# The last seven taps of half a banded filter taken from TensorE and done by four other units

**Trace summary.** How to read it: one execution, slowest core, us unless ns; L and a number is a source line. 1 busy time by engine, 2 the same in 40 slices (tenths; PEclk the granted TensorE clock), 3 DMA queues, 4 the chain that set the end, 5 groups by cost and what they waited for, 6 DMA issues and landing times.

```text
span 104.4 us, 3269 instructions
## 1 busy us (share of the span) xinstructions
PE 98.0 (94%) x1302; PEld 91.0 (87%) x1302; DVE 87.3 (84%) x181; ACT 66.8 (64%) x140; POOL 61.6 (59%) x104
## 2 busy tenths in 40 slices
PE   6947999999999999999999999999999999999980
PEld 6934779797788989898989999999999999999970
DVE  0659999899999989782956899999977999998960
ACT  5157249745979798888744044447988899995000
POOL 7925755568988988678792700000445489999100
DMA  2899811299998609993000000000000005376895
GB/s 53 259 352 251 225 39 30 55 361 312 275 154 126 103 6 162 168 140 77 0 0 6 0 6 6 0 6 6 0 6 6 0 0 193 133 255 223 269 340 203
DMA packets 29394, 12.55 MB, mean 120 GB/s; under 512 B 19440, under 2 KB 29380, under 8 KB 29380
## 3 DMA queue, kind: packets, MB, share of 16 engines
q1 hardware_dynamic: 29380, 12.35, 46.1%
HBM read 8.02 MB, written 4.33 MB: 118 GB/s over the span
## 4 chain that ended last, share of the span: by engine, by line
PE 74%; DVE 10%; DMA 4%; ACT 4%; POOL 2%; issue 2%; SPq 1%; POOLq 0%
PE xT_ps L783 10%; PE y_ps L783 10%; PE o_ps L712 6%; PE o_ps L713 6%; PE pT_ps L688 5%; PE pT_ps L696 4%; PE pT_ps L689 4%; PE xT_ps L678 4%; DMA W<-in_L_attn_W_dram 4%; DVE stats L469 3%; PE pT_ps L796 2%; PE pT_ps L804 2%; PE pT_ps L798 2%; PE o_ps L798 2%; PE xT_ps L798 2%
## 5 line engine op out<-in xcount | busy, mean ns | idle before, releaser
L305 POOL TENSOR_TENSOR lo<-p,hi 128x512 fp32r<-128x512 f32 x14 | 18.2, 1324 | 19.5 <-ACT hi L440 19.4
L299 POOL TENSOR_TENSOR x<-x,ffn 128x512 f32<-128x512 f32 x16 | 20.3, 1292 | 3.2 <-ACT ffn L362 3.2
L517 DVE STREAM_TRANSPOSE p<-pT_ps 128x512 f32<-128x512 f32 x16 | 17.1, 1106 | 4.7 <-PE pT_ps L696 4.7
L611 DVE STREAM_TRANSPOSE p<-T 128x512 f32<-128x512 f32 x16 | 16.9, 1092 | 0.0
L712 PE MATMUL o_ps<-wT,hi 128*128 128x256 f32 x64 | 16.4, 291 | 0.0
L330 ACT ACTIVATE xn<-x,shift,rstd 128x256 f32<-128x256 f32 x26 | 13.7, 591 | 3.9 <-POOL shift L282 3.9
L713 PE MATMUL o_ps<-wT,lo 128*128 128x256 f32 x64 | 15.7, 283 | 0.0
L469 DVE BATCH_NORM_STATS2 stats<-x 128x6 f32<-128x256 f32 x32 | 11.3, 405 | 3.5 <-DMA x<-n_L_attn_input_data_dram 3.5
L688 PE MATMUL pT_ps<-hi,W1h 128*128 128x512 f32 x32 | 12.8, 402 | 0.8 <-ACT hi L355 0.8
L264 POOL MEMSET T<- 128x768 f32 x16 | 11.2, 742 | 3.8 <-DVE xn L529 3.8
L689 PE MATMUL pT_ps<-hi,W1l 128*128 128x512 f32 x32 | 12.6, 395 | 0.0
(11 more groups left out here) (100 smaller groups left out, 208.9 us busy)
## 6 DMA issues: line engine op xcount, KB each, us to landing
out_dram<-x SPq DMA_DIRECT2D x15, 256.0 KB, 2.5
x<-n_L_attn_input_data_dram SPq DMA_DIRECT2D x7, 512.0 KB, 6.3
T<-padded_taps SPq DMA_DIRECT2D x16, 128.0 KB
x<-n_L_attn_input_data_dram SPq DMA_DIRECT2D x2, 256.0 KB, 2.9
W<-in_L_attn_W_dram SPq DMA_DIRECT2D x2, 256.0 KB, 4.2
ffn<-in_L_ffn_weight_dram SPq DMA_DIRECT2D x1, 256.0 KB, 4.5
W1out<-in_W1out_dram SPq DMA_DIRECT2D x1, 256.0 KB, 7.9
out_dram<-x SPq DMA_DIRECT2D x2, 128.0 KB, 2.2
```

The source lines that it names most:

```text
L299: nc.gpsimd.tensor_tensor(at, at, ffn[u][:, :].rearrange("p (t c) -> p t c", t=2), ALU.add).then_inc(ffn_added[u], 1)
L305: nc.gpsimd.tensor_tensor(ylo[h][k % PAIRS][:, :], yT[h][:, k * N:(k + 1) * N], yhi[h][k % PAIRS][:, :].bitcast(f32), ALU.subtract).then_i ...
L517: V.transpose(dst.rearrange("p r b n -> p (b n) r"), pT_ps[h][:, :].rearrange("p (n i) -> p n i", i=L)[:, :, ::-1]).then_inc(p_done[h], 1)
L611: V.transpose(yT[h][:, k * N:(k + 1) * N].rearrange("p (n i) -> p n i", i=L), src).then_inc(turned[h], 1)
```

**Starting point.**

| what | before |
|---|---|
| median of 3 runs | 106.13 us (106.10 to 106.27) |
| the profiled execution's own time | 106.17 us |
| its span in the profile | 104.4 us |
| granted TensorE clock | 1.0 of full speed |
| TensorE matmul busy | 98.0 us (94%) |
| VectorE busy | 87.3 us (84%) |
| ScalarE busy | 66.8 us (64%) |
| GpSimd busy | 61.6 us (59%) |
| chain that ended last | TensorE 74%, VectorE 10%, DMA 4%, ScalarE 4% |

**Task.**

```python
xn = _layernorm(x, axis=-1)
# attention branch; memory_weights has 41 rows, so M = 40 taps
p = jnp.matmul(xn, W1) + bias1
band = ...            # per channel: 40 taps over the current and the 39 rows before
cs = jnp.cumsum(p, axis=1)
band_sum = cs - jnp.pad(cs, ((0, 0), (M, 0), (0, 0)))[:, :t]
p = band + memory_weights[0] * (cs[:, -1:] - band_sum)
attn = jnp.matmul(p, W2) + bias2
# feed-forward branch, weights in {-1, 0, 1}
ffn = jnp.einsum('bsd,od->bso', xn, w_ternary * alpha) + bias
out = x + attn + ffn
```

**Change tried.** For the first channel half, `T` holds and the filter uses two lags; the third lag's seven taps (`LATE` is 7) are done elsewhere. ScalarE copies the last seven columns of each block of 32 out of the projection's PSUM bank (`keep_ends`), and the next chunk's projection into that bank waits for it. Four DMAs for each batch reorder these columns (`move_ends`). VectorE multiplies them by the taps and adds them up in seven steps for each batch (`late_taps`). GpSimd adds the sums to the first seven rows of each block of `yT` (`add_late`), and ScalarE's `y_high` of that half waits for it.

GpSimd adds the bias row for chunks 0 to 4, which VectorE did before. Chunk 3 is normalised half by ScalarE and half by VectorE, and its transposes follow tile by tile. From chunk 2 on `project_high` finishes one output half before the other.

```diff
+    LAGS_OF = [LAGS - 1, LAGS]
+    POOL_BIASES = 5
...
+            def move_ends(b):
+                sp.wait_ge(ends_done, (b + 1) * CPB)
+                for r in range(2):
+                    for c in range(2):
+                        sp.dma_start(ends_out[c * H + r:(c + 1) * H:2, b, LEAD:, :], ends[r * H + c:(r + 1) * H:2, b, :, :]
+                                     ).then_inc(ends_moved[b], 16)
+
             for h in range(KH):
+                if h == 1:
+                    move_ends(0)
                 sp.wait_ge(T_zeroed, (h + 1) * L // GS)
                 for q in range(Q):
-                    for lag, rows in enumerate((L, L, LATE)):
+                    for lag, rows in enumerate((L, L, LATE)[:LAGS_OF[h]]):
...
+            move_ends(1)
...
+            def add_late(k):
+
+                pool.wait_ge(turned[0], k + 1)
+                pool.wait_ge(late_step, (k // CPB + 1) * LATE)
+                n = N // L
+                at = yT[0][:, k * N:(k + 1) * N].rearrange("p (n i) -> p n i", i=L)[:, :, 0:LATE]
+                nc.gpsimd.tensor_tensor(at, at, late[:, k // CPB, (k % CPB) * n:(k % CPB + 1) * n, :], ALU.add
+                                        ).then_inc(late_added, 1)
+
+            def add_biases(k):
+
+                for u in range(2):
+                    pool.wait_ge(ffn_added[u], k + 1)
+                    at = x[:, chunk_tiles(k, 2 * u, 2), :]
+                    nc.gpsimd.tensor_tensor(at, at, biasrow[:, :].unsqueeze(1).to_broadcast([P, 2, D]),
+                                            ALU.add).then_inc(biases_by_pool, 1)
+
             for k in range(CHUNKS):
...
+                if k >= CHUNKS // 2 and k < CHUNKS - 1:
+                    pool.wait_ge(biasrow_done, 1)
+                    add_biases(k - CHUNKS // 2)
+            for k in range(CHUNKS // 2 - 1, POOL_BIASES):
+                add_biases(k)
+            add_late(0)
             for h, k in HALVES:
+                if h == 0 and k + 1 < CHUNKS:
+                    add_late(k + 1)
                 if h == 0 or k >= BY_DVE:
                     y_low(h, k)
...
+            def keep_ends(k):
+
+                act.wait_ge(p_done[0], k + 1)
+                n = N // L
+                nc.scalar.activation(ends[:, k // CPB, (k % CPB) * n:(k % CPB + 1) * n, :],
+                                     pT_ps[0][:, :].rearrange("p (n i) -> p n i", i=L)[:, :, L - LATE:], ACT.Copy
+                                     ).then_inc(ends_done, 1)
...
                 x_high(k + 1)
-                if k + 2 < CHUNKS:
+                keep_ends(k)
+                if k + 2 == FIRST:
+                    normalise_first(k + 2, k % 2)
+                elif k + 2 < CHUNKS:
                     normalise(k + 2, k % 2)
...
-                act.wait_ge(turned[h], k + 1)
+                act.wait_ge(turned[1] if h else late_added, k + 1)
...
+            def late_taps(b, steps):
+
+                for e in steps:
+                    if e == 0:
+                        V.tensor_scalar(ends_out[:, b, 0:LEAD, :], ones[:, 0:LEAD * LATE].rearrange("p (n i) -> p n i", i=LATE),
+                                        sums[:, 0, C_B1:C_B1 + 1], -1.0, ALU.mult, ALU.mult).then_inc(ends_padded, 1)
+                        dve.wait_ge(ends_padded, b + 1)
+                        dve.wait_ge(ends_moved[b], 16 * 4)
+                        V.tensor_scalar(late[:, b, :, :], ends_out[:, b, 0:NB, :], sums[:, 0, LATE - 1:LATE], None,
+                                        ALU.mult).then_inc(late_step, 1)
+                    else:
+                        dve.wait_ge(late_step, b * LATE + e)
+                        V.scalar_tensor_tensor(late[:, b, :, 0:LATE - e], ends_out[:, b, 0:NB, e:],
+                                               sums[:, 0, LATE - 1 - e:LATE - e], late[:, b, :, 0:LATE - e],
+                                               ALU.mult, ALU.add).then_inc(late_step, 1)
+
             for k in range(1, CHUNKS - 2):
                 first_phase(k, k % 2)
+            late_taps(0, range(3))
 
             first_phase(CHUNKS - 2, 0, more=1)
+            late_taps(0, range(3, LATE))
...
+            late_taps(1, range(LATE))
             dve.wait_ge(biasrow_done, 1)
-            for k in range(CHUNKS):
+            for k in range(POOL_BIASES, CHUNKS):
                 add_biases(k)
...
-                for d in range(KH):
-                    pe.wait_ge(hi_done[d], k + 1)
-                    for h in halves:
+                for a in range(KH):
+                    for c in halves:
+                        h, d = (a, c) if k >= 2 else (c, a)
+                        if h == halves[0]:
+                            pe.wait_ge(hi_done[d], k + 1)
                         if d == 0:
                             pe.wait_ge(p_done[h], k)
+                        if d == 0 and h == 0:
+                            pe.wait_ge(ends_done, k)
...
-            filter_tiles(0, SETS * SET)
+            pe.wait_ge(T_loaded[0], 16 * Q * LAGS_OF[0])
+            for S in range(SETS // KH):
+                filter_set(S)
+            pe.wait_ge(p_done[1], CHUNKS)
+            pe.wait_ge(T_loaded[1], 16 * Q * LAGS_OF[1])
+            for S in range(SETS // KH, SETS):
+                filter_set(S)
```

More of the change, by code:

```diff
@@ L56, in fsmn_ternary_layer @@
     SETS = G // 2 // SLOTS
-    SET = SLOTS * LAGS * 4
+    LAGS_OF = [LAGS - 1, LAGS]
+    POOL_BIASES = 5
     LATE = TAPS - 1 - L
@@ L67, in fsmn_ternary_layer @@
     assert TAPS - 1 + L - 1 < LAGS * L
-    C_SUM, C_MW0, C_B1, C_Y = 0, 1, 2, 3
+    C_SUM, C_MW0, C_B1, C_Y = LATE, LATE + 1, LATE + 2, LATE + 3
     EPS = 1e-5
@@ L113, in fsmn_ternary_layer @@
         ones = sb("ones", [P, P])
-        tapsum = sb("tapsum", [TAPS + 2, TAPS + C_Y])
+        tapsum = sb("tapsum", [TAPS + 2, TAPS - LATE + C_Y])
         mw = sb("mw", [TAPS + 2, D])
@@ L131, in fsmn_ternary_layer @@
         b1rep = sb("b1rep", [P, G])
+        ends = sb("ends", [P, B, NB, LATE])
+        ends_out = sb("ends_out", [P, B, LEAD + NB, LATE])
+        late = sb("late", [P, B, NB, LATE])
         W1out = sb("W1out", [P, KH, D])
@@ L183, in fsmn_ternary_layer @@
         consty_done = sem("consty_done")
-        biasrow_done, biases_added = sem("biasrow_done"), sem("biases_added")
+        biasrow_done, biases_added, biases_by_pool = sem("biasrow_done"), sem("biases_added"), sem("biases_by_pool")
+        ends_done, ends_moved = sem("ends_done"), [sem(f"ends_moved{b}") for b in range(B)]
+        ends_padded, late_step, late_added = sem("ends_padded"), sem("late_step"), sem("late_added")
         y_mm, y_done = sem("y_mm"), sem("y_done")
@@ L263, in clear_T @@
                 for i in pieces:
-                    nc.gpsimd.memset(T[:, i * GS:(i + 1) * GS, :, :, :], 0.0).then_inc(T_zeroed, 1)
+                    lags = LAGS_OF[i * GS // L]
+                    nc.gpsimd.memset(T[:, i * GS:(i + 1) * GS, 0:lags, :, :], 0.0).then_inc(T_zeroed, 1)
             def newton(k):
@@ L383, in _ @@
             normalise_first(1, 1)
+            keep_ends(0)
             act.wait_ge(taps_mm, 1)
@@ L415, in _ @@
                 first_phase(k)
+            keep_ends(CHUNKS - 1)
             act.wait_ge(W2_loaded, 16)
@@ L584, in first_phase @@
                     x_low(k + 1)
+                if k + 2 == FIRST:
+                    normalise_rest(k + 2, j)
+            def late_taps(b, steps):
[12 more added lines that the diff above has]
+                                               ALU.mult, ALU.add).then_inc(late_step, 1)
+            dve.wait_ge(taps_done, 2)
             for k in range(1, CHUNKS - 2):
                 first_phase(k, k % 2)
+            late_taps(0, range(3))
             first_phase(CHUNKS - 2, 0, more=1)
+            late_taps(0, range(3, LATE))
             V.tensor_reduce(xsum[:, :, :], xsums[:, :, :].rearrange("p h (b k) -> p h b k", b=B),
@@ L630, in finish @@
                 dve.wait_ge(o_mm[u], CHUNKS + k + 1)
-                dve.wait_ge(biases_added, 2 * k + u + 1)
+                if k < POOL_BIASES:
+                    dve.wait_ge(biases_by_pool, 2 * k + u + 1)
+                else:
+                    dve.wait_ge(biases_added, 2 * (k - POOL_BIASES) + u + 1)
                 at = x[:, chunk_tiles(k, 2 * u, 2), :]
@@ L663, in _ @@
                 dve.wait_ge(o_mm[1], 2 * CHUNKS + t)
-                dve.wait_ge(biases_added, 2 * CHUNKS)
+                dve.wait_ge(biases_added, 2 * (CHUNKS - POOL_BIASES))
                 at = x[:, TILES - 2 + t, :]
@@ L673, in transposes @@
             def transposes(k, j):
-                pe.wait_ge(xn_done, k - FIRST + 1)
+                pe.wait_ge(xn_done, k - FIRST)
                 for h in range(KH):
@@ L752, in _ @@
                 last = mm(y_ps[0][:, KH * TAPS + h * C_Y:KH * TAPS + (h + 1) * C_Y], mwout[:, h * P:(h + 1) * P],
-                          tapsum[:, TAPS:TAPS + C_Y], start=True, stop=True)
```

(22 more changed lines are left out.)

**Estimate beforehand.** TensorE was taken to bound the kernel where the change acts. From 106.1 us, 3.5 us saved in the filter and 0.4 us added gave 103.0 us, range 102.3 to 104.3 us.

**Effect.** Slower: a run takes 7.1% more time than it did.

The changed kernel takes 113.97 us (113.42 to 115.59, six executions) against 106.2 us before: 1.071 times as long, 95% interval 1.068 to 1.074. It is 7.8 us slower, where 3 us less had been forecast.

The account below looks back on a forecast made before the run.

Parts of the forecast that it names:

- TensorE's saving of 3.5 us in the filter: Filter, first channel half: four sets fall from 96 to 64 matmuls of 27.3 ns, taking 3.5 us off the path.
- VectorE's late-tap steps, priced at no more than a bias row: VectorE's queue: seven steps for the second batch, under 4.8 us, against ten dropped bias rows of 0.61 us (6.1 us).
- GpSimd's ten bias rows: GpSimd before the filter: ten adds of 1.3 us each were to fit its free time from 40 to 66 us.
- Splitting chunk 3's normalisation: First phase: the split was to give back about what the opening chunks lose, about 0.2 us.
- the opening loses: Opening chunks, where ScalarE, VectorE and GpSimd work in turn: about 0.2 us lost once through the wait for the copy.
- The turning of the filter's output: VectorE: bias rows dropped outweigh the second batch's steps, so this work starts earlier than before; no size given.
- The copies of block ends and the wait for them: First phase: ScalarE's eight copies take 0.3 us each; the next projection's wait costs 0 to 0.1 us a chunk.
- a gate met almost exactly: First phase: the next projection's wait for ScalarE's copy costs only 0 to 0.1 us a chunk.
- GpSimd's late adds: Output phase: adds of 112 columns cost 0.45 us; two in the full stretch take 0.9 us against 1.4 us of lead.
- that narrow place: Output phase, GpSimd running ten low parts without a gap: two late adds, 0.9 us, fit narrowly into 1.4 us of lead.
- the way to slower that was named: Copies delay seven projections by 0.4 us each, late adds starve the output phase by 1.5 us: 106.9 us; slower 0.05.

**Why the prediction was wrong.**

The main cause of the slowdown is that VectorE's multiplies and adds whose operands all lie in SBUF wait for a GpSimd add that is under way, and the change puts many of the one beside many of the other, in VectorE's queue ahead of work that the filter waits for. The number that shows it: the same eight late-tap instructions took 9.23 us beside GpSimd's adds and 3.62 us right after they had ended, in one execution; and with the running sum held in PSUM, at the cost of one more copy a batch and with nothing moved, the filter started 6.9 us earlier and the kernel took 107.8 us in place of 111.9 us (both with chunk 3 normalised as before the change). The Trainium skill says this in "SBUF — State Buffer", section "Who interferes with whom": "A DVE instruction with two SBUF inputs contends with a GpSimd instruction that reads SBUF". The lengths here agree, one late-tap step to one GpSimd add (3.03 us for two steps, 3.01 us for two adds), and so does the page's case that does not contend, an instruction with at most one SBUF input outside the 2-port modes: steps with one input in PSUM took 1.22 us for two.

Point by point:

- **TensorE's saving of 3.5 us in the filter.** The size was right: sets of 64 matmuls took 1.75 us, and with the sums in PSUM all four did. In the changed kernel two of them took 3.62 and 2.82 us: TensorE had stood idle ahead of the filter (0.95 us of work in 5 us), and in the 5 us after its granted clock was 0.50. That took back 2.9 us.
- **VectorE's late-tap steps, priced at no more than a bias row (0.68 us).** This is the step that failed. The bias rows of before were timed from 60.0 to 69.7 us, when GpSimd had nothing to do for 14.3 us; the steps were put where GpSimd adds back to back. In the first batch they took up to 1.5 us, and even the one of 64 columns 1.22 us; the second batch's seven, allowed under 4.8 us, took 6.2 us. The old profile had a hint: a VectorE instruction on 2 columns that took 1.18 us, beside GpSimd's feed-forward adds.
- **The first batch's steps were not in the sum at all.** They stand ahead of VectorE's last two turnings of a projection. Moving them behind these brought the filter's start forward by 6.2 us. The time rose to 116.5 us all the same, since VectorE then turned the filter's output later still and TensorE stood still for 9.1 us ahead of the last set. With their sums in PSUM they could stay where they were, and the filter started at 57.48 us, against 57.66 us before the change.
- **GpSimd's ten bias rows, 1.3 us each, were to fit its free time from 40 to 66 us.** Before the change it had 11.6 us free there, less than the 13 us asked for. They took 14.2 us and ended at 73.97 us, and with them GpSimd worked without a gap from 48.2 to 64.3 us, where the first batch's steps stand. With six of them left out the filter started 4.2 us earlier and the kernel took 111.8 us.
- **Splitting chunk 3's normalisation "gives about as much back" as the opening loses.** It cost 2.1 us: VectorE's two tiles took 2.87 us beside two GpSimd adds, against 0.74 us for the chunk before, where GpSimd did not add. With ScalarE alone again the time fell from 114.0 to 111.9 us.
- **The turning of the filter's output was to start earlier.** It started at 79.62 us, against 69.65 us before. Even with the sums in PSUM it started at 72.01 us, and then ScalarE's order of work turned this into 3.4 us of idle TensorE and a set at low clock. That cost had no term in the prediction.
- **The copies of block ends and the wait for them** (0.3 us each, a gate met almost exactly) were sized right: 0.26 us each, and once the other waits were gone TensorE waited for them 0.2 us in all. In the changed kernel 6.4 us of TensorE's waiting carry their name, 4.0 of them directly ahead of the filter, but they themselves waited 8.5 us for VectorE.
- **GpSimd's late adds** (0.45 us each, where a straight line through the two adds that they were priced by gives 0.41 us) measured 0.40 us, and the output phase kept its length (25.43 us against 25.60 us): that narrow place held. So the way to slower that was named, the copies and the late adds, was not the one that came.

The steps and the split hold all but 0.2 us of the later start: with the steps moved and chunk 3 normalised by ScalarE alone it began at 57.90 us, against 57.66 us before the change. The wait for GpSimd is shown for the steps and read from lengths for the split. For the 1.2% by which the kernel with its sums in PSUM is still slower, the place is shown (3.4 us of idle TensorE and a last set of 4.52 us in place of 2.62 us), and that GpSimd's adds make it is only argued.

**What to carry to other kernels.**

A duration holds for the neighbours that it was measured beside: before moving VectorE multiplies or adds with all operands in SBUF, look at what GpSimd does in the stretch it goes to, and price it by the GpSimd instruction when the two overlap. Where such a chain must run beside GpSimd, hold its running operand in a free PSUM bank (here 1.22 us in place of 3.03 us for two steps). And before work is added to a queue in front of something a later stage waits for, follow that queue to the next stage: here a late VectorE stopped ScalarE, which stopped TensorE, which then ran slower for some microseconds.

**What the runs showed of the hardware that was not expected.**

- The wait does not scale with the VectorE instruction. One on 14 columns took 1.24 us beside GpSimd's adds and 0.22 us without them; one on 448 columns took 1.42 and 0.45 us.
- A one-input VectorE instruction from SBUF to SBUF is held as well (the 448 columns above, and the tiles of chunk 3). Written to PSUM it took 0.69 us beside the adds: slower than the 0.45 us of the free case, but not held.
- Not every VectorE instruction on SBUF is held. Before the change four of the batch-norm statistics, SBUF to SBUF, took 1.40 us beside GpSimd's adds, and in the changed kernel 1.39 us beside an idle GpSimd:

```profile
29.78 2.55 POOL L299 TENSOR_TENSOR x<-x,ffn 128x512 f32<-128x512 f32 x2
...
30.38 1.40 DVE L469 BATCH_NORM_STATS2 stats<-x 128x6 f32<-128x256 f32 x4
```

  The turning of the filter's output, SBUF to SBUF too, took 1.12 us beside GpSimd's ten low parts before the change and 1.11 us with GpSimd idle.
- GpSimd pays a little too: its bias adds averaged 1.44 us in the changed kernel and 1.35 us with the sums in PSUM.
- After idle stretches the granted clock fell: with 9.1 us of waiting ahead of it, a set of 96 matmuls took 5.40 us in place of 2.62 us (granted clock 0.54 from 85 to 90 us); with 3.4 us of waiting, 4.52 us (0.66 from 75 to 80 us); with 2.5 us, 4.47 us (0.67 from 80 to 85 us).
